# A four-layer graph network with expert layers: node degrees turned from one row, router gates loaded as weights with the features streamed, two affine steps moved to ScalarE

## The edit

- **Degrees.** Row 0 of the spread degrees is kept by two ScalarE copies (`degrow`), and five matmuls of one row with a 1x1 one turn it to a node on each partition, ahead of the transposes of the attention's norm. The 25 matmuls are gone.
- **Gates.** The gate columns are loaded (128x8, or 128x32 for the combination weights) and the turned tiles streamed in halves of 375 and 250 columns: 8 matmuls. ScalarE copies the two halves (`logits`), five transposes bring the logits back to rows (`logit_rows`). In routers 1 to 3 the gates no longer stand between the transposes; in router 0 a chunk of features is streamed when it is copied.
- **Affine steps.** Two of the four in layer 0 go to ScalarE. Semaphore counts follow.

```diff
         combT = rF[0:E, 1504:1504 + N]
+        logT = rF[0:E, 1504:1504 + N]
+        wgtT = rF[0:32, 1504:1504 + N]
         SELf = rDE[0:E, 0:E * P].rearrange("p (e n) -> p e n", e=E)
...
         unlinked = dinvb[0:R, :]
+        degrow = dinvb[0:1, :]
         CM = rvec[0:R].rearrange("p k d -> p (k d)")[:, 0:N]
...
         LN = [16 * k if k < 2 else 16 * (k - 1) + 4 for k in range(9)]
-        RT_ACT = {0: 0, 1: 5, 2: 8, 3: 13}
+        RT_ACT = {0: 0, 1: 7, 2: 12, 3: 19}
         LAST_BN = 16 + 34 * LAYERS
...
 
+            def streamed(dst, gains, xt, i, done):
+
+                lo, hi = HALVES[i]
+                for c in range(C):
+                    mm = pe.matmul(dst[:, 0:hi - lo], gains(c), xt[:, c, lo:hi], start=(c == 0), stop=(c == C - 1))
+                mm.then_inc(done, 1)
+
             def routed_feats(k, u, r):
 
-                def logits(t):
-                    pe.wait_ge(S("tr_a" if t % 2 else "tr_v"), (2 if t % 2 else 3) * u + t // 2 + 1)
-                    gate(r, XT, t)
-                ln_to_feats(k, logits)
+                ln_to_feats(k)
+                for i in range(2):
+                    pe.wait_ge(S("tr_v"), 3 * u + 2 + i)
+                    pe.wait_ge(S("tr_a"), 2 * u + 1 + i)
+                    streamed(bank[0:E, 5 + i], lambda c: gw[:, c, GW[r]:GW[r] + E], XT, i, S("rt_pe"))
+                logit_rows(r)
 
...
 
-            def gate(r, xt, t):
-
-                for c in range(C):
-                    mm = pe.matmul(bank[0:R, 7, t * E:(t + 1) * E], xt[:, c, t * R:(t + 1) * R],
-                                   gw[:, c, GW[r]:GW[r] + E], start=(c == 0), stop=(c == C - 1))
-                if t == T - 1:
-                    mm.then_inc(S("rt_pe"), 1)
+            def logit_rows(r):
+
+                pe.wait_ge(S("rt_act"), RT_ACT[r] + 2)
+                for t in range(T):
+                    mm = pe.transpose(bank[0:R, 7, t * E:(t + 1) * E], logT[:, t * R:(t + 1) * R], ident[0:E, 0:E])
+                mm.then_inc(S("rt_pe"), 1)
 
...
                 soft_first(r, 1)
-                pe.wait_ge(S("rt_act"), RT_ACT[r] + 5)
+                pe.wait_ge(S("rt_act"), RT_ACT[r] + 7)
                 pe.wait_ge(S("comb_low"), r + 2)
...
                 mm.then_inc(S("rt_pe"), 1)
-                pe.wait_ge(S("rt_act"), RT_ACT[1] + 3)
+                pe.wait_ge(S("rt_act"), RT_ACT[1] + 5)
                 pe.wait_ge(S("ld_b2"), 32)
...
             for j, (m, lo, hi) in enumerate(GROUPS):
+                if j == 5:
+                    pe.wait_ge(S("xw_done"), 2)
                 for k in range(T):
...
             pe.wait_ge(S("msk_act"), 2 * T)
+            for t in range(T):
+                mm = pe.matmul(bank[0:R, 7, t:t + 1], degrow[:, t * R:(t + 1) * R], ones[0:1, 0:1], start=True, stop=True)
+            mm.then_inc(S("deg_pe"), 1)
             ln_to_feats(2)
-            for t in range(T):
-                for k in range(T):
-                    mm = pe.matmul(bank[0:R, 7, t:t + 1], AT[:, k, t * R:(t + 1) * R], ones[0:R, 0:1], start=(k == 0), stop=(k == T - 1))
-            mm.then_inc(S("deg_pe"), 1)
-            pe.wait_ge(S("aff_done"), 4)
+            pe.wait_ge(S("aff_done"), 2)
+            pe.wait_ge(S("aff_act"), 2)
             pe.wait_ge(S("deg_vec"), 6)
...
             project([(Wo, OT)], S("wo0_full"))
-            pe.wait_ge(S("wo0_done"), 8)
             pe.wait_ge(S("ld_small"), 48)
-            for t in range(T):
-                gate(0, YT, t)
+            for c in range(C):
+                pe.wait_ge(S("wo0_done"), 2 * c + 2)
+                for i, (lo, hi) in enumerate(HALVES):
+                    mm = pe.matmul(bank[0:E, i, 0:hi - lo], gw[:, c, GW[0]:GW[0] + E], YT[:, c, lo:hi], start=(c == 0), stop=(c == C - 1))
+                    if c == C - 1:
+                        mm.then_inc(S("rt_pe"), 1)
+            logit_rows(0)
             router(0)
...
             pe.wait_ge(S("ld_l23"), 32)
+            for i in range(2):
+                streamed(bank[0:32, 6 + i], lambda c: gw[:, c, GW["comb"]:GW["comb"] + 32], XT, i, S("bs_full"))
             for t in range(T):
-                row_group(t, XT, t, Wb, None, BASES)
-                for c in range(C):
-                    mm = pe.matmul(bank[0:R, 5, t * 32:(t + 1) * 32], XT[:, c, t * R:(t + 1) * R],
-                                   gw[:, c, GW["comb"]:GW["comb"] + 32], start=(c == 0), stop=(c == C - 1))
-                mm.then_inc(S("bs_full"), 1)
-            pe.wait_ge(S("bs_done"), 5)
+                row_group(t, XT, t, Wb, S("bs_full"), BASES)
+                if t == 1:
+                    pe.wait_ge(S("bs_done"), 2)
+                    for k in range(T):
+                        mm = pe.transpose(bank[0:R, 5, k * 32:(k + 1) * 32], wgtT[:, k * R:(k + 1) * R], ident[0:32, 0:32])
+                    mm.then_inc(S("bs_full"), 1)
+            pe.wait_ge(S("bs_done"), 2 + T)
             pe.wait_ge(S("self_loops"), 5)
...
             pe.wait_ge(S("mo_out"), 10)
-            pe.wait_ge(S("bs_done"), 2 * T)
+            pe.wait_ge(S("bs_done"), 2 + 2 * T)
             for t in range(T):
...
                 row_group(t, XT, t, W3, S("xw_full"))
-            pe.wait_ge(S("xw_done"), 2 + T)
+            pe.wait_ge(S("xw_done"), 4 + T)
             for j, (m, lo, hi) in enumerate(GROUPS):
...
 
+            def logits(r):
+
+                for i, (lo, hi) in enumerate(HALVES):
+                    act.wait_ge(S("rt_pe"), 4 * r + 1 + i)
+                    act.activation(logT[:, lo:hi], bank[0:E, i if r == 0 else 5 + i, 0:hi - lo], ACT.Copy).then_inc(S("rt_act"), 1)
+
             def router(r):
...
                     return
-                act.wait_ge(S("rt_pe"), 2 * r + 2)
+                act.wait_ge(S("rt_pe"), 4 * r + 4)
                 act.activation(combT[:, 0:500], bank[0:E, 1, 0:500], ACT.Copy).then_inc(S("rt_act"), 1)
...
                 act.activation(sx[0][:, c], XT[:, c], ACT.Copy).then_inc(S("mx_hi"), 1)
+            act.wait_ge(S("deg_vec"), 4)
+            for i, (lo, hi) in enumerate(HALVES):
+                act.activation(degrow[:, lo:hi], bank[0:1, 5 + i, 0:hi - lo], ACT.Copy).then_inc(S("xw_done"), 1)
             act.wait_ge(S("ld_l0"), 16)
...
             feats(1, XT)
+            act.wait_ge(S("tr_v"), 6)
+            act.wait_ge(S("tr_a"), 4)
+            for k in (2, 3):
+                act.activation(XT[:, k], XT[:, k], ACT.Identity, scale=fvec[:, FV["ln_g"] + k:FV["ln_g"] + k + 1],
+                               bias=fvec[:, FV["ln_b"] + k:FV["ln_b"] + k + 1]).then_inc(S("aff_act"), 1)
             def values(t, b):
...
                 values(t, 2 + t)
-            act.wait_ge(S("aff_done"), 6)
+            act.wait_ge(S("aff_done"), 4)
             feats(2, QT, gq[:, 0:1])
...
                 act.activation(YT[:, m, lo:hi], bank[:, j, 0:hi - lo], ACT.Copy).then_inc(S("wo0_done"), 1)
+            logits(0)
             for q in (1, 2):
...
             high_halves(1, ("a", 0), 0)
+            logits(1)
             router(1)
...
             feats(6, XT)
-            act.wait_ge(S("bs_full"), 5)
+            for i, (lo, hi) in enumerate(HALVES):
+                act.wait_ge(S("bs_full"), i + 1)
+                act.activation(wgtT[:, lo:hi], bank[0:32, 6 + i, 0:hi - lo], ACT.Copy).then_inc(S("bs_done"), 1)
             for t in range(T):
+                act.wait_ge(S("bs_full"), (3, 4, 6, 7, 8)[t])
                 act.activation(BS[:, t], bank[0:R, t, 0:BASES], ACT.Copy, scale=dinvr[:, t:t + 1]).then_inc(S("bs_done"), 1)
...
                 act.activation(xH[2][:, k], XT[:, k], ACT.Copy).then_inc(S("mx_hi"), 1)
+            logits(2)
             for q in (1, 2):
...
             high_halves(3, ("a", 0), 0)
+            logits(3)
             router(3)
...
                 c = Chain(dve, S("rt_vec"), ROUTED[r])
-                dve.wait_ge(S("rt_pe"), 2 * r + 1)
+                dve.wait_ge(S("rt_pe"), 4 * r + 3)
                 logits = bank[0:R, 7, 0:T * E].rearrange("p (t e) -> p t e", t=T)
...
                 c(dve.tensor_tensor(LG[:], LG[:], bcast(red[:, 0], E), ALU.subtract))
-                dve.wait_ge(S("rt_act"), RT_ACT[r] + 1)
+                dve.wait_ge(S("rt_act"), RT_ACT[r] + 3)
                 c(dve.tensor_reduce(red[:, 1], EX[:], AX.X, ALU.add))
...
                 if r in (0, 2):
-                    dve.wait_ge(S("rt_act"), RT_ACT[r] + 5)
+                    dve.wait_ge(S("rt_act"), RT_ACT[r] + 7)
                     for b, lo, hi in ((1, 0, 500), (2, 500, N)):
...
             dve.wait_ge(S("tr_a"), 4)
-            for k in range(C):
+            for k in (0, 1):
                 c(dve.tensor_scalar(XT[:, k], XT[:, k], fvec[:, FV["ln_g"] + k:FV["ln_g"] + k + 1],
...
             assert c.n == 32
-            dve.wait_ge(S("aff_done"), 6)
+            dve.wait_ge(S("aff_done"), 4)
             feats(2, QT, gq[:, 0:1])
...
             c = Chain(dve, S("h3_scaled"))
-            dve.wait_ge(S("xw_done"), 2)
```

(1 more changed line is left out.)

## The computation

```
# graph layer 0: mean over the edges that arrive
cnt = segment_sum(ones(edges), dst, n)
mean_agg = segment_sum(x[src], dst, n) / maximum(cnt, 1)[:, None]
h = batch_norm(mean_agg @ W_l.T + b_l + x @ W_r.T);  x = relu(h) + x

# feed-forward 0: attention, then eight experts, all of them weighed
hx = layernorm(x, ln_g, ln_b)
q, k, v = hx @ Wq, hx @ Wk, hx @ Wv          # causal attention, then y = o @ Wo
gate = softmax(y @ gate_W + gate_b)          # router 0, 512 -> 8
out = einsum(expert_outputs(y), gate)

# feed-forward 1, 2, 3: router over eight experts
gate = softmax(x_normed @ Wg + bg)           # routers 1, 2, 3, 512 -> 8

# graph layer 2: bases and their combination weights
bases = x @ W_bases                          # 512 -> 256
weights = x @ W_comb + b_comb                # 512 -> 32

# graph layers 2 and 3 use the degrees too: norm = dinv[row] * dinv[col]
```

## Baseline

| | before |
|---|---|
| median of 3 runs | 1863.3 us |
| lowest, highest | 1854.17, 1866.24 us |
| profiled execution's own time, its span | 1858.2, 1855.7 us |
| granted TensorE clock, mean | 0.913 of full |
| TensorE, VectorE, ScalarE, GpSimd busy | 87%, 66%, 49%, 15% |

### Its profile

How to read it: one execution, slowest core, us unless ns; L and a number is a source line. 1 busy time by engine, 2 the same in 40 slices (tenths; PEclk the granted TensorE clock), 3 DMA queues, 4 the chain that set the end, 5 groups by cost and what they waited for, 6 DMA issues and landing times. The chain is left out here.

```text
span 1855.7 us, 26256 instructions
## 1 busy us (share of the span) xinstructions
PE 1606.7 (87%) x8514; PEld 1270.5 (68%) x8514; DVE 1228.1 (66%) x2086; ACT 903.8 (49%) x1486; POOL 279.3 (15%) x267
## 2 busy tenths in 40 slices
PE   6697999998996999567999968398779999999997
PEld 6577556786774877356777744386467888888885
DVE  7853354246454455558888956625359999999996
ACT  1122145333551364116988810242137887788874
POOL 2200162001120011133000034300045000000003
PEclk9897899799998999758999989589969999999999
DMA  9001000003001001223674140000425416965002
GB/s 295 23 1 46 0 1 1 12 1 136 35 2 35 1 2 58 91 67 136 220 284 152 34 152 0 0 1 1 204 56 211 195 65 254 373 243 226 17 23 89
DMA packets 42346, 173.62 MB, mean 94 GB/s; under 512 B 10100, under 2 KB 10353, under 8 KB 26786
## 3 DMA queue, kind: packets, MB, share of 16 engines
q1 hardware_dynamic: 28702, 153.94, 22.3%
q0 software_dynamic: 8960, 10.29, 2.1%
q10 hardware_dynamic: 4608, 8.39, 1.2%
HBM read 275.74 MB, written 19.51 MB: 159 GB/s over the span
## 5 line engine op out<-in xcount | busy, mean ns | idle before, releaser
L650 POOL DMA_INDIRECT sb_W<-slots_out,sb_slus x20 | 28.4, 1422 | 628.6 <-DMA slots_out<-sb_rC 623.2
L723 PE MATMUL bank<-sb_ident,sb_XN 125*128 125x125 f32 x160 | 33.5, 390 | 84.1 <-DVE sb_XN L1683 79.8
L789 PE MATMUL bank<-sb_W,sb_XT 128*125 128x512 f32 (+1 forms) x240 | 99.6, 570 | 1.9 <-DVE sb_XT L1652 1.5
L353 DVE TENSOR_TENSOR sb_XT_r<-sb_W,sb_XT_r 128x1024 fp32r<-128x1024 f32 x68 | 82.8, 1218 | 24.1 <-ACT sb_XT_r L1392 24.1
L1748 DVE COPY sb_rA<-bank 125x625 f32<-125x625 f32 (+4 forms) x60 | 43.3, 722 | 73.2 <-PE bank L821 73.2
L353 DVE TENSOR_TENSOR sb_rA_r<-sb_W,sb_rA_r 128x1024 fp32r<-128x1024 f32 x68 | 83.1, 1223 | 11.7 <-ACT sb_rA_r L1392 11.7
L821 PE MATMUL bank<-sb_ident,sb_rF 125*125 125x125 f32 x520 | 85.0, 289 | 6.2 <-DVE sb_rA L1748 3.0
L1304 ACT ACTIVATE sb_rF<-sb_rF,sb_nmx 125x625 f32<-125x625 f32 (+4 forms) x120 | 88.3, 738 | 2.9 <-DVE sb_nmx L1739 2.8
L723 PEld LDWEIGHTS bank<-sb_ident,sb_XN 125*128 125x128 f32 x160 | 29.9, 216 | 87.2 <-DVE sb_XN L1683 82.6
L593 POOL TENSOR_TENSOR sb_rstd<-sb_ve,sb_half 125x5 f32<-125x5 f32 (+1 forms) x17 | 19.0, 1115 | 468.4 <-DVE sb_ve L1669 267.5
L1739 DVE CUSTOM_DVE_ANT_0 sb_rF<-bank,sb_rG 125x625 f32<-125x625 f32 x80 | 61.6, 804 | 35.4 <-issue 35.4
(11 more groups left out here) (453 smaller groups left out, 4880.0 us busy)
## 6 DMA issues: line engine op xcount, KB each, us to landing
sb_W<-in_w_m SPq DMA_DIRECT2D x204, 1024.0 KB
sb_rDE<-in_w_m SPq DMA_DIRECT2D x17, 1024.0 KB
sb_rC<-slots_in SPq DMA_DIRECT2D x34, 256.0 KB, 2.7
sb_W<-in_w_g SPq DMA_DIRECT2D x8, 1024.0 KB, 4.9
slots_out<-sb_rC ACTq DMA_DIRECT2D x32, 256.0 KB, 2.1
slots_in<-sb_rC SPq DMA_DIRECT2D x1, 4608.0 KB, 14.8
sb_W<-in_w_a SPq DMA_DIRECT2D x4, 1024.0 KB, 30.6
sb_W<-in_w_m SPq DMA_DIRECT2D x2, 2048.0 KB, 18.9
```

Source lines behind the costliest of these rows:

```text
L353: eng.tensor_tensor(lo, src[:, HALF * h:HALF * (h + 1)], hi.bitcast(F32), ALU.subtract).then_inc(split(r, p, h, b, "lo")[0], 1)
L650: pool.indirect_dma_start(out=G[r][k][:, t], out_offset=None, in_=YS[0:P * KEPT], in_offset=bass.IndirectOffsetOnAxis(ap=slus[:, k, t:t + ...
L723: mm = pe.transpose(bank[:, t, c * R:(c + 1) * R], src[:, t, c * P:(c + 1) * P], ident[0:R, 0:R])
L789: mm = pe.matmul(bank[0:R, b, 0:cols], x[:, c, t * R:(t + 1) * R], w[:, c, 0:cols], start=(c == 0), stop=(last and c == C - 1))
```

## Expected

Where changed, the kernel was taken as a chain: TensorE, eviction, small VectorE steps, TensorE. Savings 6.2 + 2.3 + 0 - 1.3 = 7.2 us, perhaps 1 more; a little under the 1863 median less 8 gives 1854 us, 1845 to 1864.

## On the chip

Change in run time: -1.2%.

| | kernel before | changed kernel |
|---|---|---|
| median | 1862.29 us (4 runs) | 1836.74 us (4 runs) |
| lowest, highest | 1854.17, 1866.24 | 1833.11, 1839.63 |
| profiled execution's own time, its span | 1858.2, 1855.7 | 1837.81, 1835.4 |
| granted TensorE clock, mean | 0.913 | 0.927 |

The ratio is 0.9877, 95% interval 0.985 to 0.9905: faster, by 18 to 28 us, about 1.2%. The forecast was 1854 us, 1845 to 1864.

What follows compares the result with a forecast made beforehand.

Steps and rivals of the forecast that it cites:

- Degrees of layer 0: Layer 0, ahead of the projections: five matmuls replace 25, so projections start at 186.4 instead of 192.6, 6.2 us saved.
- Router 0: Gates streamed right behind the projection at full clock: 1.8 us saved, 2.3 with the clock kept up behind.
- Routers 1 to 3: Transposes at clock 0.50, rise 3.7 us into the stream: logits at 808.2 against 808.5, nothing won or lost.
- Base combinations: Forty loads, 3.9 us, become a 4.2 us stream and 1 us of transposes: 1.3 us lost.
- The strongest way to the other side: Clock low in three streams (2.8 us lost each, 8.4), ScalarE's copies queue, later routers move the slots: 1868 us.

Runs made afterwards that it cites:

- second set: The unchanged changed kernel measured again against newer runs of the kernel before: 1841.14 us against 1856.48, ratio 0.992.

## Looking back

### Why the prediction was wrong

The kernel became 25.6 us faster by the first medians (ratio 0.9877, 0.985 to 0.9905) and 15.3 us by a second set (0.992, 0.9901 to 0.994). The two profiled executions differ by 20.3 us of span. The forecast was 1854 us, 1845 to 1864, that is 8 us or so; the measured 1836.7, and the 1841.1 of the second set, lie under the range.

- **Degrees of layer 0: right.** The forecast gave 6.2 us for replacing 25 matmuls (10.5 us) by five and halving VectorE's affine steps, since the projections behind waited for both. The traces show 6.5 us; the five took 2.25 us against at most 2 forecast. With this part alone the kernel takes 0.9975 (0.9958 to 0.9993) of the time before, and its trace shows 6.3 us.
- **Router 0: right mechanism, size too small.** Forecast 2.3 us, 1.8 up to the logits and 0.5 behind them; measured 3.9, 2.5 up to the logits and 1.3 behind. The clock stayed full behind the projection, through the stream, as forecast. But five logit transposes, with 8 loaded rows and 8 columns, took 0.71 us where 1.3 were allowed, and the first expert matmuls also kept the full clock, each starting 0.17 us after the last instead of 0.31. In the kernel before the clock had fallen to 0.50 within the gates. No run changed router 0 alone, so these shares are read from two traces.
- **Routers 1 to 3: the step that failed.** The forecast let the transposes run at half clock and the clock rise 3.7 us into the stream behind them, as it had behind the start of layer 0's projections; the stream would take 6.1 us, and the logits come at 808.2 us against 808.5: nothing won. This was the wrong start. The rise came out of the transposes themselves: at router 1 of the changed kernel the clock is 0.50 up to 791.0 us, where the 20 transposes end, and 1.00 for the stream, which takes 4.38 us. At router 2 it rose 0.9 us into the stream, at router 3 before the transposes ended. In the kernel before, gates of 8 columns stand between the transposes, and the clock stays at 0.50 from the first transpose to the logits, 12.5 us, though TensorE is busy without a break. The three routers together take 44.3 us instead of 52.1: 7.8 us that the forecast had as 0. This is the main cause of the miss: the traces gave 20 us where the sum had 7.2, and 7.8 of the difference stand here.
- **It is the order, not the streaming.** In the kernel before, with nothing changed but that the old gates of routers 1 to 3 stand behind all transposes, the routers take 43.4 us and the kernel 0.9957 (0.9943 to 0.997) of its time. With the old gates back between the transposes in the changed kernel they take 53.5 us, behind the transposes 44.7 (in both, 1.3 of it is a longer wait at router 3). Streamed they take 44.3, so at these routers the new form earned nothing beyond the order: it saves gate time, and spends it on two copies by ScalarE and five transposes.
- **It is the clock.** With the narrow gates run between the transposes and the streams behind them, the same streams take 7.18, 6.15 and 6.60 us instead of 4.38, 4.78 and 4.38, and the whole kernel 1866.5 us in its one execution. In all twelve routers traced with gates between the transposes (three in each of four kernels) the last 24 gate records take 5.05 us, the pace of clock 0.50; in all twelve with the transposes alone in front the gates or streams run faster. The old gates behind the transposes take 5.26 us at router 1, where at 0.50 they would take about 8.4 (an estimate from those 5.05 us). Whether it is the few columns or the many loads of these gates that keeps the clock low was not separated. The Trainium skill (TensorE: Matmul & The Clock Gate, "What's actually happening") says that "the default state is throttled, and activity releases the throttle". The release behind plain transposes agrees (0.50, then 1.00); by that sentence alone the gates between them would release it too, and they did not in 11.7 us of unbroken work. The measurement decides: being busy was not enough here.
- **Base combinations: the number agreed by luck.** The forecast lost 1.3 us by streaming them (4.2 us and 1 of transposes for 3.9), and this pair of traces shows 1.2 lost. But there the stream began at the low clock and took 6.26 us. In the four other executions of the streamed form it took 4.40, and the stage from transposes to adjacency 19.2 to 19.8 us, against 20.1 to 22.3 in three executions of the old form: nothing was lost. The term that the forecast left out is a wait: the adjacency matmuls had waited 2.02 us for the last of ScalarE's copies of the bases, and with these copies spread between the groups they wait 0.56.
- **The rest.** Behind router 2, up to the last spread of the combine weights, the traces show 2.2 us more. The stretch takes 15.6 to 15.9 us in the changed kernel (twice) and with the old gates back between the transposes, and 17.8 to 17.9 in the other five executions, among them the changed kernel with the old gates behind the transposes. In the short ones the clock is full from 3.5 to 4.5 us into the stretch for some 7 us, in the others from 5.2 to 5.9 us for some 3.4. What moves the clock there stays open. Between router 1 and layer 2 the traces show another 1.3 us; that stretch took 281.9 to 285.8 us in eight executions of all kernels, so it is no gain of the change.
- **The strongest way to the other side** was a clock that stayed low in the three streams. It was the right question and went the other way. With gates between the transposes and streams behind them it came near: 7.18, 6.15 and 6.60 us, against 8.4 forecast for a stream wholly at the low clock.

Main cause, outright: of some 20 us, 6.5 are the degree matmuls that stood alone on the path (with two affine steps), 3.9 router 0, and 7.8 the routers 1 to 3, where 8-column gates no longer stand between the transposes and TensorE's clock rises about as the stream begins instead of after the router.

### What to carry to other kernels

Look at the granted clock of each short stretch before pricing what follows it: a group of tiny matmuls laced between transposes can hold TensorE at half clock, and moving it behind them costs nothing and gave 6 to 11 us here. Price a changed stage with the clock that its new neighbours leave it, not with the clock of the old order. When a change brings a new form and a new order together, run the order alone: here it earned all that the routers' new form seemed to. And look at a stage in several executions before crediting it with a microsecond or two: the bases' stage lost 1.2 us in one pair of traces and lost nothing in four others.

### What the runs showed of the hardware

- TensorE stayed at clock 0.50 while busy from 788.3 to 800 us without a break (11.68 us, transposes with 8-column matmuls between them), against a rise 3.2 to 5.2 us after the first of 20 transposes alone (routers 1 to 3 of the changed kernel).
- It can also fall while TensorE is busy: at router 0 of the kernel before it was full at 335 to 336 us, 0.58 over the next 2 us and 0.50 over the 4 after that, through 8-column gates without a break.
- The rise does not come at a fixed point. The 20 transposes took 4.43 us at router 1 and 3.89 at router 3, where the clock rose inside them; ahead of the bases it was still 0.50 when the stream began in one execution and full in four; and in layer 0 of the kernel before it stayed 0.50 through 4.4 us of transposes and 10.5 us of one-column matmuls behind them. In layer 0's aggregation two executions differed by 3.0 us: in one the clock had fallen in a 2.7 us pause of TensorE ahead of it, in the other not.
- Five f32 transposes of 8 x 125 took 0.71 us at the full clock.
